# Scan order, narrow reciprocals, full rows of maxima and an unrolled layer normalisation in a four-layer hybrid

**Trace summary.** How to read it: one execution, slowest core, us unless ns; L and a number is a source line. 1 busy time by engine, 2 the same in 40 slices (tenths; PEclk the granted TensorE clock), 3 DMA queues, 4 the chain that set the end, 5 groups by cost and what they waited for, 6 DMA issues and landing times. The chain is left out here.

```text
span 7373.7 us, 96720 instructions
## 1 busy us (share of the span) xinstructions
PE 6172.5 (84%) x30519; PEld 3518.0 (48%) x30519; DVE 5401.8 (73%) x9730; ACT 3541.5 (48%) x6184; POOL 1695.8 (23%) x1370
## 2 busy tenths in 40 slices
PE   5989566666767689898767999999995699999998
PEld 4767322222222256564323333333332278888886
DVE  6878667776777656564667888888883358888887
ACT  4757443333333333334022666666663345555554
POOL 1111134443444334344010000000001032233321
PEclk9999877778777799999886999999998799999999
DMA  2000001111111000000002000000002423222221
GB/s 43 2 9 2 13 32 46 47 45 50 46 46 46 36 1 1 1 1 4 0 26 99 18 17 23 25 24 24 25 7 78 119 55 59 53 53 55 58 54 47
DMA packets 152849, 255.42 MB, mean 35 GB/s; under 512 B 41564, under 2 KB 121412, under 8 KB 141156
## 3 DMA queue, kind: packets, MB, share of 16 engines
q1 hardware_dynamic: 152404, 249.91, 12.8%
HBM read 208.62 MB, written 40.70 MB: 34 GB/s over the span
## 5 line engine op out<-in xcount | busy, mean ns | idle before, releaser
L618 DVE TENSOR_REDUCE l3s_part_max<-l3s_max_ps 128x1 f32<-128x512 f32 (+3 forms) x2304 | 1349.8, 640 | 256.0 <-PE l3s_max_ps L540 184.1
L597 ACT ACTIVATE l3s_weights<-l3s_exp_ps 128x1024 f32<-128x1024 f32 (+3 forms) x1152 | 1035.9, 952 | 661.5 <-PE l3s_exp_ps L519 403.2
L1634 ACT ACTIVATE lf_w<-lf_w_ps 128x512 fp32r<-128x512 f32 x1024 | 654.3, 645 | 623.9 <-PE lf_w_ps L1575 601.0
L1667 DVE TENSOR_TENSOR lf_w<-lf_w_ps,lf_w 128x512 fp32r<-128x512 f32 x1024 | 700.0, 685 | 234.5 <-ACT lf_w L1634 234.3
L540 PE MATMUL l3s_max_ps<-l3s_k,l3s_q 48*128 48x512 f32 (+3 forms) x2304 | 743.3, 473 | 92.2 <-DVE l3s_part_max L618 36.0
L2413 DVE TENSOR_TENSOR_SCAN ss_h<-ss_decay_ps,ss_state,ss_drive 128x512 f32<-128x512 f32 x512 | 639.0, 1272 | 222.3 <-ACT ss_decay_ps L2308 200.5
L2352 POOL TENSOR_TENSOR ss_drive<-ss_dx,ss_b_row 128x1024 f32<-128x1024 f32 x256 | 603.0, 2358 | 772.0 <-DVE ss_h L2413 770.8
L1575 PE MATMUL lf_w_ps<-lf_toep,lf_u 128*128 128x512 f32 x3072 | 756.8, 395 | 10.2 <-POOL lf_toep L1557 8.9
L1593 PE MATMUL lf_y_ps<-lf_w,stu_nk 128*128 128x512 f32 x3072 | 741.8, 390 | 0.0
L540 PEld LDWEIGHTS l3s_max_ps<-l3s_k,l3s_q 48*128 48x128 f32 x2304 | 322.3, 190 | 751.9 <-DVE l3s_part_max L618 633.2
L2247 PE MATMUL ss_y_ps<-ss_hc,ident 128*128 128x512 f32 x1024 | 651.5, 771 | 0.0
(11 more groups left out here) (353 smaller groups left out, 9753.0 us busy)
## 6 DMA issues: line engine op xcount, KB each, us to landing
ss_b_row<-ss_rows_dram SPq DMA_DIRECT2D x68, 1024.0 KB, 4.6
stu_toep_raw<-stu_spectra SPq DMA_DIRECT2D x256, 260.0 KB, 5.0
l_qk<-l3p_part SPq DMA_DIRECT2D x8, 2048.0 KB, 10.1
l3s_q<-l_qk SPq DMA_DIRECT2D x64, 128.0 KB
l3s_k<-l_qk SPq DMA_DIRECT2D x64, 128.0 KB
l_ctx<-l3s_out SPq DMA_DIRECT2D x256, 32.0 KB
stu_u_freq<-sf_u_hat SPq DMA_DIRECT2D x64, 128.0 KB, 2.4
lf_u_raw<-stu_u_freq SPq DMA_DIRECT2D x64, 128.0 KB, 5.5
```

The lines of the kernel that those rows point to most:

```text
L597: act.activation(weights[:, e % PW_RING, :, q0:CH], exp_ps[:, e % E_RING, :, q0:CH], ACT.Exp, scale=scale)\
L618: dve.tensor_reduce(part_max[:, u, t, ck:ck + 1], max_ps[:, g % M_RING, 0:width], AX, ALU.max).then_inc(reduced, 1)
L1634: act.activation(w[0][:, G % WB, :, b, :, par], w_of(n), ACT.Copy).then_inc(high, 1)
L1667: dve.tensor_tensor(w[1][:, G % WB, :, b, :, par], w_of(n), w[0][:, G % WB, :, b, :, par].bitcast(F32), ALU.subtract)\
```

**Starting point.**

| what | us |
|---|---|
| median of 2 runs | 7371.92 |
| the profiled execution's own time | 7375.5 |
| its span | 7373.7 |
| PE busy | 6172.5 (84%) |
| DVE busy | 5401.8 (73%) |
| ACT busy | 3541.5 (48%) |
| POOL busy | 1695.8 (23%) |

**Task.**

```python
# layer 0: two neighbourhood attentions (4 heads, 7x7 window, relative bias), then a layer norm with gain and shift
x = x + LN(na2d(na2d(_gn(x)))) * ln_g + ln_b
# layer 1: selective scan, 256 inner channels, 16 states
xn = LN(_gn(x)) * norm_w + norm_b
xin, z = split(xn @ in_proj_w.T);  xc = silu(conv_b + causal_conv4(xin))
dt, B_ssm, C_ssm = split(xc @ x_proj_w.T);  delta = softplus(dt @ dt_proj_w.T + dt_proj_b)
def step(h, inp):
    dA_t, dBu_t, C_t = inp          # dA = exp(delta * A), dBu = delta * B_ssm * xc
    h = dA_t * h + dBu_t
    y = jnp.einsum('bdn,bn->bd', h, C_t)
    return (h, y)
x = x + ((ys + xc * D) * silu(z)) @ out_proj_w.T
# layer 2: causal attention over 4096 tokens, then 8 experts, top 2, each behind a layer norm
t = t + softmax(q @ k.T / sqrt(T) + mask) @ v
t = t + experts(_ln_t(t))
# layer 3: 8-head causal attention and a spectral filter, each behind a layer norm
t = t + _L3_attn_ref(_ln_t(t), ...)
t = t + _L3_ffn_ref(_ln_t(t), ...)

def _ln_t(v, eps=1e-5):
    m = jnp.mean(v, axis=-1, keepdims=True)
    s = jnp.var(v, axis=-1, keepdims=True)
    return (v - m) / jnp.sqrt(s + eps)
```

**Patch.** Layer normalisation becomes one unrolled pipeline: TensorE gives a mean and, three chunks later, a variance; VectorE centres chunk n and then scales chunk n - 8; the reciprocal root is written to PSUM and not to SBUF; with a gain, two operations replace two or three. In the scan, VectorE weighs state n - 1 between the two scans of state n, with three buffers of h and not two; the side work of the next chunk lies in other slots and ScalarE's is cut into smaller steps; the selection table has 16 selectors and not 32. In the neighbourhood attention, the reciprocal is taken of 128x4 values and GpSimd spreads it to 128x128, and the copy of head 3 moves from VectorE to ScalarE. In the causal attention, the product with the maxima takes all 128 rows, of which all but three are zero. Lines that `layer_norm` loses are left out here and stand in the kernel above.

```diff
@@ -181,77 +181,83 @@
 LN_UNIT = 4
+LN_BANKS, LN_LAG, LN_SPAN = 3, 3, 8
 def layer_norm(nc, k, tag, src, dst, eps, gain=None, shift=None, add_to=None):
     with ExitStack() as c:
         m = Memory(nc, c)
+        mean_ps, var_ps = m.ps(f"{tag}_mean", [P, 2, CH]), m.ps(f"{tag}_var", [P, LN_BANKS, CH])
+        rstd_ps = m.ps(f"{tag}_rstd", [P, LN_BANKS, CH])
+        square, log = m.sb(f"{tag}_square", [P, 2, CH]), m.sb(f"{tag}_log", [P, LN_UNIT, CH])
+        mean_ready, centered, square_ready, var_ready, logged, rstd_ready, scaled, shifted = (
             m.sem(f"{tag}_{n}") for n in ("mean_ready", "centered", "square_ready", "var_ready", "logged", "rstd_ready",
+                                          "scaled", "shifted"))
         block = c.enter_context(nc.Block())
+        def need(eng, sem, count):
+            if count > 0:
+                eng.wait_ge(sem, count)
+
+        def at(n):
+            return slice(n * CH, (n + 1) * CH)
         @block.tensor
         def _(pe):
+            for n in range(NCH + LN_LAG):
+                if n < NCH:
+                    need(pe, centered, n - 1)
+                    pe.matmul(mean_ps[:, n % 2, :], k["mean"][:, :], src[:, at(n)], start=True, stop=True).then_inc(mean_ready, 1)
+                v = n - LN_LAG
+                if v >= 0:
+                    pe.wait_ge(square_ready, v + 1)
+                    need(pe, logged, v + 1 - LN_BANKS)
+                    pe.matmul(var_ps[:, v % LN_BANKS, :], k["mean"][:, :], square[:, v % 2, :], start=True, stop=True)\
+                      .then_inc(var_ready, 1)
         @block.gpsimd
         def _(pool):
+            for n in range(NCH):
+                pool.wait_ge(centered, n + 1)
+                need(pool, var_ready, n - 1)
+                pool.tensor_tensor(square[:, n % 2, :], dst[:, at(n)], dst[:, at(n)], ALU.mult).then_inc(square_ready, 1)
         @block.scalar
         def _(act):
+            for n0 in range(0, NCH, LN_UNIT):
+                for n in range(n0, n0 + LN_UNIT):
+                    act.wait_ge(var_ready, n + 1)
+                    need(act, rstd_ready, n + 1 - LN_UNIT)
+                    act.activation(log[:, n % LN_UNIT, :], var_ps[:, n % LN_BANKS, :], ACT.Ln, bias=k[eps][:, :]).then_inc(logged, 1)
+                for n in range(n0, n0 + LN_UNIT):
+                    act.wait_ge(logged, n + 1)
+                    need(act, scaled, n + 1 - LN_BANKS)
+                    act.activation(rstd_ps[:, n % LN_BANKS, :], log[:, n % LN_UNIT, :], ACT.Exp, scale=-0.5).then_inc(rstd_ready, 1)
         @block.vector
         def _(dve):
+            for n in range(NCH + LN_SPAN):
+                if n < NCH:
+                    dve.wait_ge(mean_ready, n + 1)
+                    dve.tensor_tensor(dst[:, at(n)], src[:, at(n)], mean_ps[:, n % 2, :], ALU.subtract).then_inc(centered, 1)
+                v = n - LN_SPAN
+                if v < 0:
+                    continue
+                dve.wait_ge(rstd_ready, v + 1)
+                dve.wait_ge(square_ready, v + 1)
+                if gain is None:
+                    dve.tensor_tensor(dst[:, at(v)], dst[:, at(v)], rstd_ps[:, v % LN_BANKS, :], ALU.mult).then_inc(scaled, 1)
+                    continue
+                dve.scalar_tensor_tensor(dst[:, at(v)], dst[:, at(v)], gain, rstd_ps[:, v % LN_BANKS, :], ALU.mult, ALU.mult)\
+                   .then_inc(scaled, 1)
+                dve.wait_ge(scaled, v + 1)
+                if add_to is None:
+                    dve.tensor_scalar(dst[:, at(v)], dst[:, at(v)], shift, None, ALU.add).then_inc(shifted, 1)
+                else:
+                    dve.scalar_tensor_tensor(add_to[:, at(v)], dst[:, at(v)], shift, add_to[:, at(v)], ALU.add, ALU.add)\
+                       .then_inc(shifted, 1)
 def group_norm(nc, k, tag, src, dst):
@@ -725,6 +731,7 @@
             @block.vector
             def _(dve):
                 dve.memset(ones[:, :], 1.0).then_inc(filled, 1)
+                dve.memset(minus_max[:, :], 0.0).then_inc(filled, 1)
                 dve.memset(ones32[:, :], 1.0).then_inc(filled, 1)
         layer_norm(nc, k, "l2a_ln", X, XN, "eps5")
         for b in range(BATCH):
@@ -820,7 +827,7 @@
                 bank, cols = exp_ps[:, place % L2_EXP, :], slice(s * CH + q0, (s + 1) * CH)
                 exp_free(pe, place)
                 product(bank[:, q0:CH], kk, slice(j * P, (j + 1) * P), q, cols)
-                mm = pe.matmul(bank[:, q0:CH], ones[96:99, :], minus_max[96:99, cols], start=False, stop=True, skip_group_check=True)
+                mm = pe.matmul(bank[:, q0:CH], ones[:, :], minus_max[:, cols], start=False, stop=True, skip_group_check=True)
...
         low = m.sb(f"{tag}_low", [P, NH0])
         prob = m.sb(f"{tag}_prob", [P, PROB_RING, KEYS])
         prob_t = m.sb(f"{tag}_prob_t", [KC, RING, NH0, NKC * P])
-        total, recip = m.sb(f"{tag}_total", [P, RING, NH0]), m.sb(f"{tag}_recip", [P, RING, NH0, D0])
+        total, recip = m.sb(f"{tag}_total", [P, RING, NH0]), m.sb(f"{tag}_recip", [P, RING, NH0])
+        wide = m.sb(f"{tag}_wide", [P, RING, NH0, D0])
         inv_t, shift = m.sb(f"{tag}_inv_t", [P, P]), m.sb(f"{tag}_shift", [P, 1])
         mean_t = m.sb(f"{tag}_mean_t", [P, RING, P])
...
                 for h in range(2, NH0):
                     pool.tensor_tensor(cells(table[:, kind, h, :]), raw_of(kind, h), cells(masks[:, corner[kind][0], :]),
                                        ALU.add).then_inc(p_made, 1)
+
+            def widen(t):
+                pool.wait_ge(inverted, t + 1)
+                need(pool, spread, t + 1 - RING)
+                pool.tensor_copy(wide[:, t % RING, :, :], recip[:, t % RING, :].unsqueeze(2).to_broadcast([P, NH0, D0]))\
+                    .then_inc(widened, 1)
 
             take(0)
                 for kind in range(NKIND):
                     if first_use[kind] == t + 1:
                         make(kind)
+                if t:
+                    widen(t - 1)
+            widen(NT - 1)
 
         @block.tensor
...
                 mm.then_inc(turned, 1)
 
             def turn_inverse(t):
-                pe.wait_ge(inverted, t + 1)
+                pe.wait_ge(widened, t + 1)
                 need(pe, spread_copied, t)
                 need(pe, s_read, min(t + 3, NT) * NH0)
-                pe.matmul(s_ps[:, 1, 384:CH], recip[:, t % RING, :, :].rearrange("p h d -> p (h d)"), k["ident"][:, :],
+                pe.matmul(s_ps[:, 1, 384:CH], wide[:, t % RING, :, :].rearrange("p h d -> p (h d)"), k["ident"][:, :],
                           start=True, stop=True, skip_group_check=True).then_inc(spread, 1)
 
             def copy(t, h):
                 act.wait_ge(turned, t * NH0 + h + 1)
                 need(act, o_ready, (t + 1 - RING) * NH0)
-                act.activation(prob_t[:, t % RING, h, :], t_ps[0:KC, h % 2, 0:NKC * P], ACT.Copy).then_inc(even_copied, 1)
+                act.activation(prob_t[:, t % RING, h, :], t_ps[0:KC, h % 2, 0:NKC * P], ACT.Copy).then_inc((even_copied, odd_copied)[h % 2], 1)
 
             def result(t):
                     weights(t, 3)
                 if 1 <= t <= NT:
                     copy(t - 1, 2)
+                    copy(t - 1, 3)
 
         @block.vector
 
             def invert(t):
                 dve.wait_ge(p_ready, (t + 1) * NH0)
-                need(dve, spread, t + 1 - RING)
-                dve.reciprocal(recip[:, t % RING, :, :], total[:, t % RING, :].unsqueeze(2).to_broadcast([P, NH0, D0]))\
+                need(dve, widened, t + 1 - RING)
+                dve.reciprocal(recip[:, t % RING, :], total[:, t % RING, :])\
                    .then_inc(inverted, 1)
 
                             make(kind)
                 if 2 <= t:
                     mean(t - 2)
-                if 1 <= t <= NT:
-                    copy(t - 1, 3)
 
@@ -2015,8 +2031,8 @@
 LOW = 64
 CPI = T // CH
 UNITS = NST * NHF
-A_RING, U_RING, H_RING, HC_RING, B_RING, B_GROUP = 3, 2, 2, 2, 2, 4
-TAIL_AT = 12
+A_RING, U_RING, H_RING, HC_RING, B_RING, B_GROUP = 3, 2, 3, 2, 2, 4
+TAIL_AT = 11
...
                 for n in (1, 0):
                     pe.matmul(g_ps[:, n, :], w_dt[:, n * P:(n + 1) * P], rows[0:DTR, :], start=True, stop=True).then_inc(S["dt_ready"], 1)
 
-            steps = [(1 + n * NCONV + TAP - tap, project_x(n, tap)) for n in range(NHF) for tap in range(TAP, -1, -1)]
-            steps += [(12, project_z(0)), (13, project_z(1)), (17, project_rows), (19, project_dt)]
-
+            steps = [(2 * n + (TAP - tap) // 2, project_x(n, tap)) for n in range(NHF) for tap in range(TAP, -1, -1)]
+            steps += [(6, project_z(0)), (7, project_z(1)), (12, project_rows), (17, project_dt)]
 
             def spread_c(ch, n):
                 pe.wait_ge(S["weighed"], ch.unit(NST, n + 1))
-                pe.matmul(c_ps[:, :], pick[:, NST + n % NST, :], dbl[:, (ch.buf + n // NST) % 2, :], start=True, stop=True)\
```

(62 more changed lines are left out.)

**Effect.** The kernel now needs 3.9% less time.

The kernel takes 7086.85 us (median of 2 runs, 7072.52 to 7101.19) against 7371.92 us. The ratio is 0.9613, with a 95% interval from 0.9521 to 0.9705. The profiled execution spans 7070.7 us, 303.0 less than the one before (7373.7).

| stage, by its first instruction in the two traces | gain, us | forecast |
|---|---|---|
| neighbourhood attention (next stage starts at 814.5, now 765.6) | 48.9 | 58 |
| six layer normalisations (31.6, 18.2, 11.7, 12.3, 10.5, 12.5) | 96.8 | 70 |
| scan (995.9 to 2539.1, now 896.6 to 2361.1) | 78.7 | 195 |
| causal attention of layer 2 (2592.0 to 3441.1, now 2402.3 to 3180.2) | 71.2 | 10 |
| the rest | 7.4 | 0 |

What follows compares the result with a forecast made beforehand. Each stage has its own bound: VectorE in the scan, TensorE taking over in neighbourhood attention and leading layer normalisation and causal attention. 195 + 58 + 70 + 10 = 333 us off 7372 gives 7039, shaded to 7055, between 6960 and 7180.

Steps and rivals of the forecast that it cites:

- The scan: Scan, bound by VectorE: about 85 us of idle before the weighing and 110 of 200.5 us waiting for decays go, together 195 us.
- The smaller steps of ScalarE: Scan: ScalarE's side work in pieces of one or two instructions, covered by three decays made ahead, saves 110 of 200.5 us.
- The maxima in full rows: Causal attention, TensorE 96% busy: same columns stream, at most pauses around 288 narrow weight loads shorten; 10 us, less the clearing.
- Layer normalisation: Six calls: one pipeline takes about 47 us, not 57; four plain give 10 us each, two with gain about 15: 70 us.
- Neighbourhood attention: 128 tiles: VectorE loses about 1.4 us a tile, but TensorE takes over as bound; 0.45 us a tile, 58 us in all.

**Why the prediction was right in its total and wrong in its main term.**

**The outcome.** The change makes the kernel 285 us faster (7371.92 to 7086.85 us). Its four parts act in stages that follow one another, and their gains add up: the unrolled layer normalisation alone brought 94.7 us, the full rows of maxima alone 68.5 us, the scan 78.7 us and the neighbourhood attention 48.9 us by the stage starts, 291 us together. No single part is the main cause. Within the scan, the new slots with ScalarE's smaller steps brought 100 us alone, and the new order of scan and weighing cost 20 us alone. I had forecast 7055 us, between 6960 and 7180. That the time lies in this range is luck: the scan gave 116 us less than forecast and the neighbourhood attention 9 us less, while the causal attention gave 61 us and the layer normalisation 27 us more.

**The scan: 195 us forecast, 78.7 measured. This step failed.** I reckoned that weighing the state before, between the two scans, takes away the 85 us that VectorE idles before the weighing, since its scan is then always finished, and I put the waits that this makes elsewhere at nothing. The idle time did go (103.0 to 6.8 us in the whole change), but it was not gained. With the new order alone it fell to 24.0 us, and the kernel got 20 us slower (7377.52 to 7397.56). TensorE's queue is paced by the weighing: it spreads the next row of C after it, then sums, then does the projections of the next chunk. With the weighing a scan later, those products come later, and ScalarE, whose queue runs ahead of VectorE, stands before them (539.7 us in all before, 580.2 with the new order alone). It can't make decays meanwhile, and VectorE's wait for decays rose from 200.5 to 295.7 us. What shows the chain is the kernel after with ScalarE's side steps moved one or two slots later and its copy of the output into X one state later: ScalarE's wait for products fell from 538.3 to 235.2 us, VectorE's for decays from 251.8 to 36.7 us, the scan from 1465 to 1289 us, and the kernel to 6908.35 us. It was expected between 6960 and 7030 us, so the chain cost more than I thought. The Trainium skill, page "Perfetto Trace Analysis", section "Tensor Engine Instruction (MATMUL, LD_WEIGHTS)", says that ACT, DVE and GPSIMD are strict FIFO; the trace agrees, with ScalarE idle 6.01 us before one tanh while the decays behind it wait.

**The smaller steps of ScalarE: 110 us forecast; with the new slots, 100 measured alone.** The new slots and smaller steps alone, with the old order, took VectorE's wait for decays from 200.5 to 89.5 us and the kernel from 7377.52 to 7277.35 us. I had given all of it to the splitting of ScalarE's side work, and that reason isn't shown: no run splits without moving slots. The trace speaks for the slots too. ScalarE's waits for products fell at the tanh of z (95.7 to 30.7 us) and at the magnitudes (91.3 to 17.9 us), parts of which now lie one or two slots further behind TensorE's. They rose at the tanh of x (81.8 to 107.7 us), whose first half used to lie six slots behind and now lies two.

**The maxima in full rows: 10 us forecast, about 70 measured.** I counted the same columns, took TensorE's 96% busy for a bound and thought only of the loads' own pauses. The busy share hid the loss: over the first image's attention the busy time itself fell from 370.05 to 335.85 us. What was mis-sized is what a narrow product does to the next load. After the start of the 3-row product the next full weight load started 0.32 us later; with the 128-row product, 0.01 us later. With 32 rows nothing was gained (7378.00 against 7377.52 us), with 128 rows 68.5 us. So what costs is that the product fills a part of the array's rows, not the number three. Both narrow products began at partition 96; another place, or a height between 32 and 128 rows, was not run. The Trainium skill, page "TensorE: Matmul & The Clock Gate", section "The mechanism", says that weight loads overlap with running matmuls only when their row group differs. This trace shows otherwise for full products: the next full load started 0.01 us into a product of the same rows, and 0.32 us into the 0.38 us of a narrow one; here the measurement decides.

**Layer normalisation: 70 us forecast, 94.7 measured alone.** I let TensorE lead with its 37 us busy, plus filling and draining, 47 us a call. TensorE needs only 31 us there now, and the plain call takes 41 us. After the first chunks ScalarE leads: 29.39 us busy, eight table loads of 1.28 us among them. The 57 us that I set against the 47 were too many as well, since that stretch began 4 us before the call: a plain call took 53 us before, so four gave 47 us and not 40. I had also said that both calls with a gain lose a VectorE operation. Only the one that adds to X does (64 to 48 operations), and it gave 32 us and not 15: VectorE had been busy 45.44 of its 76 us, with four operations a chunk, three of them one behind the other. The other keeps its 48 operations and gave 18 us. TensorE's granted clock rose in both calls (0.76 to 0.84 and 0.77 to 0.84); its share of these gains is open. The Trainium skill, page "ScalarE: Activation LUTs", section "Table sets: the hidden batching unit", says that one set, natural_log_exp_and_others, has both ln and exp; the trace loads a table at each switch all the same, 1.28 us each.

**Neighbourhood attention: 58 us forecast, 48.9 measured.** The bound moved as forecast. TensorE was busy 339.79 of 402 us in the first call before and 329.71 of 352 after, and VectorE's wait for its scores rose from 60.7 to 138.8 us. The size was 9 us high. No run made this part alone: the 48.9 us are the difference of the stage starts, and what the reciprocal and the moved copy each gave is open.

**What to carry to other kernels.**

Before moving an operation to fill an idle gap, ask which other engine takes its pace from it: here the new order alone closed 79 us of a gap, and the kernel got 20 us slower, because TensorE's products came later for ScalarE's queue. When side work is laid into slots, count for each engine how far it runs ahead of the others, and put the consumer's slot behind the producer's by that much; up to two slots more, with the copy of the output into X one state later, were worth 178 us, and no other distance was tried. In a stream of full matmuls, test a product of a few rows padded with zeros to all 128, also where TensorE already looks fully busy.

**What the runs showed of the hardware that was not expected.**

A matmul of 3 or of 32 rows (both from partition 96) between full ones delayed the next weight load by 0.31 us against one of 128 rows. At 288 such products that was 68.5 us, though all stream the same columns and the clear of the padding is included.

TensorE's granted clock in the scan moved with the change, for the same 1882 instructions: 0.78 over 1543 us before (1062 us busy), 0.78 over 1564 us with the new order alone (1046), 0.85 over 1448 us with the new slots and smaller steps alone (996), 0.82 over 1465 us after (1033) and 0.88 over 1289 us with the later steps (942). So the 20 us that the order cost alone came at the same clock. Part of the 100 us of the slots, and of what the later steps gained beyond their range, may be that clock; no run here separates it.
